# A new front part for a state-space and feed-forward kernel on eight cores

## The edit

- The context and the input weights are loaded in halves (`k`), each with its own semaphore. The gate input `xg_sb` is issued after both halves have landed, as are the biases `dt_b` and `d_skip`. The projection goes over `k` outside and blocks inside. 9 warming matmuls stand ahead of it in place of 14.
- `u_sb` now holds twice u (v times 1 + tanh(v/2)); the halves move into the x_proj weights, `d_skip` and delta times u.
- The diagonals of the convolution are one VectorE instruction in place of 8, the decode table is one in place of 16 and stands behind the first two blocks of u, and the diagonals of `d_skip` are ScalarE's.
- The VectorE convolution finishes block 2 before block 3; u goes in the order 2, 3, 0, 1.
- Softplus goes block by block; ln follows each exp directly (with bias 1), from the table set that holds both. Tables are loaded by hand.
- The gating of z stands behind the scans of state 0, and its turning and copies follow in state 1. `decode(1)` stands behind the skip product.
- `b_rows` can be loaded once the projection is done (the buffers were laid out anew), and `load_idx(3)` follows the second of them.

```diff
-        XP_ORDER = (2, 3, 0, 1)
-        U_ORDER = (0, 2, 3, 1)
-        WARM = 14
+        XP_ORDER = (2, 0, 3, 1)
+        U_ORDER = (2, 3, 0, 1)
+        V_COUNT = {2: 1, 3: 2, 0: 4, 1: 6}
+        WARM = 9
...
@@ sync
-            sp.dma_start(ctx_sb[:], ctx_t.rearrange("(k p) l -> p k l", p=P)).then_inc(S["ctx_loaded"], 16)
-            sp.dma_start(win_sb[:], win_t.rearrange("(k p) e -> p k e", p=P)).then_inc(S["win_loaded"], 16)
-            sp.dma_start(xg_sb[:], x_gate.rearrange("(s p) h -> p s h", p=P)).then_inc(S["xg_loaded"], 16)
+            for k in range(KM):
+                sp.dma_start(ctx_sb[:, k, :], ctx_t[k * P:(k + 1) * P, :]).then_inc(in_loaded[k], 16)
+                sp.dma_start(win_sb[:, k, :], win_t[k * P:(k + 1) * P, :]).then_inc(in_loaded[k], 16)
...
+            sp.wait_ge(in_loaded[KM - 1], 32)
+            sp.dma_start(xg_sb[:], x_gate.rearrange("(s p) h -> p s h", p=P)).then_inc(S["xg_loaded"], 16)
             load_idx(0)
             load_idx(1)
             load_idx(2)
-            load_idx(3)
...
@@ scalar
-            cast(0)
-            act.wait_ge(S["vec_loaded"], 64)
-            act.activation(neg_a[:], neg_a[:], ACT.Exp).then_inc(S["setup_act"], 1)
...
-            cast(1)
-
-            for et in U_ORDER:
+            for i, et in enumerate(U_ORDER):
                 if et < CONV_PE:
                     act.wait_ge(S["v_ready"], et + 1)
-                    v = bank[CONV_BANK[et]][:]
+                    act.activation(delta[:, et, :], bank[CONV_BANK[et]][:], ACT.Identity, bias=vec[:, 0, et:et + 1])\
+                        .then_inc(S["vh_ready"], 1)
+                    act.activation(v_tanh[:, et, :], bank[CONV_BANK[et]][:], ACT.Tanh, scale=0.5,
+                                   bias=cb_half[:, et:et + 1]).then_inc(S["vh_ready"], 1)
                 else:
                     act.wait_ge(conv_step[et - CONV_PE], KC)
-                    v = delta[:, et, :]
-                act.activation(v_half[:, et, :], v, ACT.Identity, scale=0.5, bias=cb_half[:, et:et + 1])\
-                    .then_inc(S["vh_ready"], 1)
-                act.activation(v_tanh[:, et, :], v, ACT.Tanh, scale=0.5, bias=cb_half[:, et:et + 1])\
-                    .then_inc(S["vh_ready"], 1)
+                    act.activation(v_tanh[:, et, :], delta[:, et, :], ACT.Tanh, scale=0.5).then_inc(S["vh_ready"], 1)
+                if i == 1:
+                    cast(0)
...
+            act.preload_act_table_set("natural_log_exp_and_others")
+            act.wait_ge(S["halves_ready"], 3)
+            for et in range(ET):
+                act.mul(d_diag[:, et, :], ident, d_half[:, et:et + 1]).then_inc(S["skip_diag"], 1)
             act.wait_ge(S["xdbl_ready"], 1)
             act.copy(xdbl[:], bank[6][0:NX, :]).then_inc(S["xdbl_copied"], 1)
+            cast(1)
...
                 act.activation(v_half[:, et, :], v_half[:, et, :], ACT.Exp, scale=-1.0).then_inc(S["exp_ready"], 1)
+                act.wait_ge(S["exp_ready"], et + 1)
+                act.activation(du[:, et, :], v_half[:, et, :], ACT.Ln, bias=1.0).then_inc(S["ln_ready"], 1)
...
-            for et in range(ET):
-                act.wait_ge(S["t_ready"], et + 1)
-                act.activation(du[:, et, :], du[:, et, :], ACT.Ln).then_inc(S["ln_ready"], 1)
-            for s in range(IN_SCAN):
-                copy_units(s)
-                cast(s + 2)
-            act.wait_ge(S["ud_ready"], TT)
+            copy_units(0)
+            cast(2)
+            act.wait_ge(S["ct_ready"], 1)
             for r in range(DEC_RING):
                 decay(r)
             for tt in range(TT):
+                act.wait_ge(S["ud_ready"], tt + 1)
                 act.copy(acc_d[:, tt, :], bank[TURN_BANK[tt]][:]).then_inc(S["ud_copied"], 1)
-
-            act.wait_ge(S["zn_ready"], ST)
-            act.activation(z_tanh, zn, ACT.Tanh).then_inc(S["ztanh_ready"], 1)
+            copy_units(1)
+            cast(3)
+            act.preload_act_table_set("exp_and_others")
...
                 if n == 0:
+                    act.wait_ge(S["zn_ready"], ST)
+                    act.activation(z_tanh, zn, ACT.Tanh).then_inc(S["ztanh_ready"], 1)
+                if n == 1:
                     for tt in range(TT):
                         act.wait_ge(S["gzt_ready"], tt + 1)
                         act.copy(gz[:, tt, :], bank[TURN_BANK[tt]][:]).then_inc(S["gz_copied"], 1)
...
@@ vector
+            def take(i):
+                et = U_ORDER[i]
+                dve.wait_ge(S["vh_ready"], V_COUNT[et])
+                dve.scalar_tensor_tensor(u_sb[:, et, :], v_tanh[:, et, :], 1.0, delta[:, et, :],
+                                         ALU.add, ALU.mult).then_inc(S["u_ready"], 1)
...
+            take(0)
+            take(1)
+            dve.wait_ge(step, 12)
+            dve.tensor_tensor(table[:].rearrange("p q (two c) -> p (q two) c", two=2),
...
             planes(0)
...
+            take(2)
+            take(3)
...
+            def rounding(et):
                 dve.wait_ge(S["exp_ready"], et + 1)
-                dve.tensor_scalar(du[:, et, :], v_half[:, et, :], 1.0, None, ALU.add).then_inc(S["w_ready"], 1)
+                dve.tensor_scalar(v_tanh[:, et, :], v_half[:, et, :], 1.0, None, ALU.add).then_inc(S["w_ready"], 1)
...
+            rounding(0)
             for et in range(ET):
...
+                if et + 1 < ET:
+                    rounding(et + 1)
+                finish_delta(et)
+                if et:
+                    delta_u(et - 1)
+            delta_u(ET - 1)
...
-            dve.wait_ge(S["ztanh_ready"], 1)
-            dve.scalar_tensor_tensor(zn, z_tanh, 1.0, zn, ALU.add, ALU.mult).then_inc(S["gz_ready"], 1)
             for n in range(DS):
                 scans(n)
+                if n == 0:
+                    dve.wait_ge(S["ztanh_ready"], 1)
+                    dve.scalar_tensor_tensor(zn, z_tanh, 1.0, zn, ALU.add, ALU.mult).then_inc(S["gz_ready"], 1)
                 for s in range(SCAN_STEPS[n], SCAN_STEPS[n + 1]):
                     planes(s)
...
@@ tensor
-            pe.wait_ge(S["ctx_loaded"], 16)
-            pe.wait_ge(S["win_loaded"], 16)
-            for et in XP_ORDER:
-                for k in range(KM):
+            for k in range(KM):
+                pe.wait_ge(in_loaded[k], 32)
+                for et in XP_ORDER:
                     m = pe.matmul(bank[3 + et][:], win_sb[:, k, et * P:(et + 1) * P], ctx_sb[:, k, :],
                                   start=(k == 0), stop=(k == KM - 1))
```

More of the change, by code:

```diff
@@ L103, in mamba_ffn @@
         vec = sb("vec", [P, 3, ET])
-        cb_half = sb("cb_half", [P, ET])
+        halves = sb("halves", [P, 2 * ET + 1])
+        cb_half, d_half, keep_half = halves[:, 0:ET], halves[:, ET:2 * ET], halves[:, 2 * ET:2 * ET + 1]
         consts = sb("consts", [P, 2 * P + 2])
@@ L112, in mamba_ffn @@
         lut_hi16 = sb("lut_hi16", [P, NPAIR], F16)
-        lut_hi = sb("lut_hi", [P, NPAIR])
-        lut_lo = sb("lut_lo", [P, NPAIR])
+        lut_parts = sb("lut_parts", [P, PLANES, 2])
         table = sb("table", [P, PLANES, P], F16)
@@ L133, in mamba_ffn @@
         with ExitStack() as before:
-            ctx_sb = sb("ctx_sb", [P, KM, L], stack=before)
-            win_sb = sb("win_sb", [P, KM, DI], stack=before)
             xpad = sb("xpad", [P, ET, L + KC - 1], stack=before)
@@ L146, in mamba_ffn @@
             xdbl = sb("xdbl", [NX, L], stack=before)
+            sb("pad", [P, 564], stack=before)
+            ctx_sb = sb("ctx_sb", [P, KM, L], stack=before)
+            win_sb = sb("win_sb", [P, KM, DI], stack=before)
         with ExitStack() as scanning:
@@ L186, in mamba_ffn @@
         idx_loaded = [sem(f"idx_loaded{i}") for i in range(2)]
+        in_loaded = [sem(f"in_loaded{k}") for k in range(KM)]
         conv_step = [sem(f"conv_step{i}") for i in range(2)]
@@ L245, in _ @@
             sp.wait_ge(S["b_stored"], 16)
-            sp.wait_ge(S["u_ready"], ET)
-            sp.wait_ge(S["zn_ready"], ST)
-            sp.wait_ge(S["ctt_ready"], 1)
+            sp.wait_ge(S["xp_ready"], ET)
             for g in range(NGRP):
@@ L257, in _ @@
                     .then_inc(b_loaded[g % 2], 16)
+                if g == 1:
+                    load_idx(3)
             for s in range(SCAN_STEPS[DS - 2 * GRP], NS - 2):
@@ L273, in _ @@
             pool.wait_ge(S["consts_loaded"], 16)
+            pool.tensor_scalar(keep_half, keep, 0.5, 1.0, ALU.mult, ALU.mult).then_inc(S["halves_ready"], 1)
+            pool.wait_ge(S["cb_loaded"], 16)
+            pool.tensor_scalar(cb_half, vec[:, 0, :], 0.5, 1.0, ALU.mult, ALU.mult).then_inc(S["halves_ready"], 1)
+            pool.wait_ge(S["proj_loaded"], 32)
+            pool.tensor_scalar(xproj_sb[:], xproj_sb[:], 0.5, 1.0, ALU.mult, ALU.mult).then_inc(S["proj_half"], 1)
+            pool.wait_ge(S["vec_loaded"], 48)
+            pool.tensor_scalar(d_half, vec[:, 2, :], 0.5, 1.0, ALU.mult, ALU.mult).then_inc(S["halves_ready"], 1)
```

(84 more changed lines are left out.)

22 lines of the change are left out of this document (13 added, 9 removed).

## The computation

```python
x = jnp.einsum('ed,bld->bel', in_proj_w, hidden_states)          # 256 -> 512 channels
xc = causal depthwise convolution of x, 4 taps, conv_w
u = jax.nn.silu(xc + conv_b[None, :, None])
x_dbl = jnp.einsum('ke,bel->bkl', x_proj_w, u)                   # dt_lo, B, C: 16 rows each
delta = jax.nn.softplus(jnp.einsum('er,brl->bel', dt_proj_w, dt_lo) + dt_proj_b[None, :, None])
A = -jnp.exp(A_log)
# per time step, 16 states for each channel
dA = jnp.exp(d_t[..., None] * A)
state = state * dA + (d_t * u_t)[..., None] * B_t[:, None, :]
y_t = jnp.einsum('ben,bn->be', state, C_t)
# after the scan
y = y + D[None, :, None] * u
y = y * jax.nn.silu(z)                                           # z = layernorm(x)
# then: x = x + y;  x = x + down(silu(gate(n)) * up(n)), n = layernorm(x)
# gate, up and down: w = lut[idx]
```

## The kernel as it stood

| measure | before |
|---|---|
| median of 3 runs | 279.1 us (278.78 to 279.84) |
| profiled execution, its time | 279.56 us |
| profiled execution, span of the slowest core (core 7) | 277.4 us |
| VectorE (DVE) busy | 240.4 us, 87% |
| TensorE (PE) busy | 219.7 us, 79% |
| ScalarE (ACT) busy | 189.2 us, 68% |
| GpSimd (POOL) busy | 93.8 us, 34% |
| moved in the first two of 40 slices (6.9 us each) | 137 and 267 GB/s |
| chain that ended last, by engine | DVE 58%, PE 20%, issue 8%, ACT 8%, DMA 3% |

### Its profile

How to read it: one execution, slowest core, us unless ns; L and a number is a source line. 1 busy time by engine, 2 the same in 40 slices (tenths; PEclk the granted TensorE clock), 3 DMA queues, 4 the chain that set the end, 5 groups by cost and what they waited for, 6 DMA issues and landing times.

```text
span 277.4 us, 3319 instructions; the slowest of 8 cores (271.2 to 277.4 us)
## 1 busy us (share of the span) xinstructions
PE 219.7 (79%) x1086; PEld 116.6 (42%) x1086; DVE 240.4 (87%) x472; ACT 189.2 (68%) x304; POOL 93.8 (34%) x49
## 2 busy tenths in 40 slices
PE   6499995069898789878987878878607999699992
PEld 2143233044343334333433444332205888377760
DVE  0498999899999999999999999988889899987522
ACT  0139599465688947994699588978898999831310
POOL 0000260608428853776376747371410000000000
PEclk9799979557999999999999997999756989799997
DMA  5934009500852956867839299852000000000002
GB/s 137 267 97 151 5 12 195 212 0 0 227 154 63 256 136 159 240 160 199 226 121 251 51 227 228 187 117 76 0 1 0 4 0 2 0 0 2 0 0 78
DMA packets 12945, 29.41 MB, mean 106 GB/s; under 512 B 4320, under 2 KB 4448, under 8 KB 12928
## 3 DMA queue, kind: packets, MB, share of 16 engines
q1 hardware_dynamic: 7984, 21.40, 25.2%
q0 software_dynamic: 2016, 7.60, 15.1%
q10 hardware_dynamic: 2928, 0.19, 0.7%
HBM read 22.60 MB, written 0.56 MB: 83 GB/s over the span
## 4 chain that ended last, share of the span: by engine, by line
DVE 58%; PE 20%; issue 8%; ACT 8%; DMA 3%; DVEq 0%; POOL 0%; SPq 0%; POOLq 0%; ACTq 0%
DVE plane L579 23%; DVE h L649 21%; PE bank L910 6%; PE bank L925 5%; DVE pair L708 5%; DMA win_sb<-in_win_t 3%; PE bank L817 3%; PE bank L806 3%; PE bank L825 1%; ACT idx_s L366 1%; ACT wd L358 1%; PE bank L888 1%; DVE v_half L620 1%; ACT v_half L414 1%; DVE stats L606 1%
## 5 line engine op out<-in xcount | busy, mean ns | idle before, releaser
L806 PE MATMUL bank<-plane,table 128*128 128x512 f16 (+1 forms) x432 | 111.0, 395 | 15.7 <-ACT w_gu L354 11.2
L299 POOL TENSOR_TENSOR h<-du,b_rows 128x2048 f32<-128x2048 f32 x15 | 68.1, 4539 | 61.2 <-DVE plane L579 50.1
L579 DVE TENSOR_SCALAR plane<-idx_s 128x1024 f16<-128x1024 int16 (+1 forms) x216 | 74.0, 417 | 1.7 <-ACT idx_s L366 1.7
L806 PEld LDWEIGHTS bank<-plane,table 128*128 128x128 f16 x432 | 41.7, 101 | 78.9 <-DVE plane L579 23.3
L649 DVE TENSOR_TENSOR_SCAN h<-bank,h 128x512 f32<-128x512 f32 x64 | 72.9, 1201 | 0.0
L375 ACT ACTIVATE bank<-delta,neg_a 128x512 f32<-128x512 f32 x64 | 41.8, 687 | 31.5 <-DVE h L649 31.5
L910 PE MATMUL bank<-xt_hi,w_gu 128*128 128x256 f16 (+1 forms) x176 | 40.2, 278 | 0.2 <-ACT xt_lo L507 0.2
L910 PE MATMUL bank<-xt_lo,w_gu 128*128 128x256 f16 (+1 forms) x176 | 40.1, 278 | 0.0
L366 ACT ACTIVATE idx_s<-idx_in,consts 128x1024 int16<-128x1024 int32 (+1 forms) x27 | 30.8, 1142 | 1.1 <-DMA idx_in<-in_idx_dn 1.0
L476 ACT ACTIVATE pair<-bit,lut_s,lut_d 128x512 f32<-128x512 int16 x42 | 30.3, 808 | 0.0
L872 PE MATMUL bank<-consts,h 128*128 128x128 f32 x128 | 22.0, 297 | 7.9 <-DVE h L649 7.3
(11 more groups left out here) (112 smaller groups left out, 209.4 us busy)
## 6 DMA issues: line engine op xcount, KB each, us to landing
idx_in<-in_idx_gu SPq DMA_DIRECT2D x20, 512.0 KB, 5.2
b_rows<-b_scratch SPq DMA_DIRECT2D x8, 512.0 KB, 6.3
acc_d<-y_part POOLq DMA_DIRECT2D x7, 512.0 KB, 8.4
z_t<-y_part POOLq DMA_DIRECT2D x6, 512.0 KB, 7.1
idx_in<-in_idx_dn SPq DMA_DIRECT2D x10, 256.0 KB, 5.3
xg_sb<-in_x_gate SPq DMA_DIRECT2D x1, 1024.0 KB, 12.4
idx_d<-in_idx_dn POOLq DMA_DIRECT2D x1, 768.0 KB, 12.2
idx_in<-in_idx_gu SPq DMA_DIRECT2D x2, 384.0 KB, 6.0
```

The costliest lines, as they stand in the source:

```text
L299: pool.tensor_tensor(h[:, n % HSLOTS], du[:], b_rows[:, g % 2, n % GRP:n % GRP + 1, :].to_broadcast([P, ET, L]), ALU.mult).then_inc(S["db_ ...
L579: dve.tensor_scalar(plane[:, s % 2, q, 0:w], idx_s[:, s % 2, 0:w], float(q), None, ALU.is_equal).then_inc(S["planes_ready"], 1)
L806: m = pe.matmul(bank[DEC_BANK[k % 3]][:, 0:w], table[:, q, :], plane[:, s % 2, q, c:c + w], start=(q == 0), stop=(q == PLANES - 1))
```

## Measured

The kernel now needs 2.9% less time.

The changed kernel takes 270.63 us (median of 4 runs, 270.01 to 271.11); the kernel before, run beside it, takes 278.94 us (278.47 to 279.84). The ratio is 0.971, with a 95% interval of 0.9685 to 0.9734: 8.3 us less. Two of the later executions ran in a slower state, with some cores at a lower granted clock (276.29 us with the index tile moved, 282.67 us with the input part alone), and are left out of the comparisons.

The account below looks back on a forecast made before the run. VectorE was taken as nearly always busy from the first scan to about 200 us. Front part 5 us plus gating 4.4 us make 9.4 us, less 0.3 us taken back: 270.0 us, between 266.5 and 274.0 us.

Parts of the forecast that it names:

- the gating: Between first state and first scans: moved behind the scans, gating costs about 1.3 us, without the 1.24 us wait; 4.4 us less.
- the front part: Ahead of the first state: projection starts near 6 us, 5 us sooner, and convolution, softplus and first state follow; 5 us booked.
- Scans that start earlier end the kernel earlier by the same amount: From first scan to about 200 us VectorE is nearly always busy, so an earlier scan ends the kernel earlier by almost as much.
- The first half of the step: At the projection: inputs there at about 7 us instead of 10.83, first halves earlier, so it starts near 6 us.
- Holding the gate input back: At the input loads: without 1 MB of gate input sharing transfers, inputs should be there at about 7 us instead of 10.83.
- The 0.3 us taken back: Deducted from the 9.4 us sum for chained convolution steps and ScalarE's later gate copies.
- The strongest way to the other side: Waiting for halves, the clock falls, the 8.80 us projection doubles, ScalarE stalls first scans; about 281 us; slower: 0.03.

Follow-up runs that it names:

- the index tile moved: The changed kernel with the first index tile loaded ahead of the gate input instead of behind it: 271.24 us (median of three executions), ratio 0.972.
- the input part alone: The kernel before with context and weights in halves, projection with k outside, gate input held back, 9 warming matmuls: 277.48 us, ratio 0.994.

## Looking back

### Why the prediction was right, and where it missed

The prediction was 270.0 us, in the range 266.5 to 274.0; 270.63 us was measured. Its direction and its larger gain, the gating, held. The other term, the front part, was too large and went by a path that was not the limiting one. That the total came within 0.7 us is in part luck: the terms measured in the traces add up to 7.3 us (2.9 and 4.4) in the profiled pair, and the mean span of all executions fell by 7.9 us, where 9.1 were forecast; in the kernel's times it was 8.3 us, and where the last 0.4 us come from is open.

**The main cause is the gating of z.** The prediction said that behind the first scans it costs about 1.3 us instead of a wait of 1.24 and 4.43 us, 4.4 us less. Measured: 1.20 us, and the way from the first state to the second state's scans went from 15.02 to 10.60 us, 4.4 us, in the mean of the cores. With this move alone in the kernel before, the time fell from 279.13 to 274.86 us, 4.3 us. The reason given, that GpSimd's state ran beside it, is shown: with the gating left where it was and only GpSimd's second state held back, the same instruction took 1.23 us in the mean instead of 4.31, and the kernel 275.53 us. In the kernel before, on core 7, GpSimd's state ran from 50.59 to 55.08 us and the gating, recorded from 51.74 us, ended at 56.17; on core 0 GpSimd's ended at 52.39 and the gating at 53.47. On all 8 cores the gating ends 1.1 us after GpSimd, as if it had not begun before. (The 4.41 us that the prediction gave for GpSimd's state was only the part of it before 55 us, where the row that it read ends; the instruction took 4.49 us.) The Trainium skill, "SBUF — State Buffer", section "Who interferes with whom", says that a VectorE instruction with two SBUF inputs contends with a GpSimd instruction that reads SBUF, and that the ports the two share are an exclusive lock. By that rule the gating, which reads two SBUF operands and was issued second, waits and the scans, which take one operand from PSUM, do not; the traces agree, with 4.57 us for four scans beside GpSimd and 4.55 with GpSimd idle.

**Scans that start earlier end the kernel earlier by the same amount.** This held: from the second state's scans to the end it is 212.2 us before and after, and 211.6 to 212.7 us in six variants.

**The front was sized wrong: 5 us were booked, 2.9 us came** at the first state, in the mean of the cores of the profiled pair (up to 3.8 us against two other executions with the old front part). The first half of the step was nearly right: the inputs, expected at about 7 us, were in at 8.84 us on the slowest core, their first halves were enough, and the projection starts 4.1 us earlier (9.49 to 5.44 us). What failed is the path: that the earlier projection moves all behind it, while fused and moved set-up gives little and VectorE's work stays the same. VectorE had not been waiting for the projection. In the kernel before it began its set-up when the constants landed, at 9.53 us in the mean, and went straight on into its convolution at 16.06 us on every core, while the first block had been copied at 13.37. Now the constants are there at 6.73 us, 2.8 us earlier, and the set-up takes 3.5 us for 6.5, for in place of 24 small instructions of diagonals and table only one larger one stands ahead of the convolution; of these 5.8 us 1.0 go into a wait for the projected block, so the convolution starts 4.8 us earlier (11.22 us). With the input part alone in the kernel before, the set-up unchanged, it was 2.5 us. Behind the start of the convolution VectorE then got 2.1 us more to do: the table (1.22 us) now stands there, the convolution in chained steps takes 5.65 us for 4.76, softplus by blocks 13.55 us for 12.97 in the mean, the planes 5.8 us for 5.5, against 0.87 us of skip diagonals gone to ScalarE. The stretch from convolution to first state grew from 30.57 to 32.46 us, with waits of 0.9 and 0.7 us in it. So 1.9 of the 4.8 us went back into VectorE's own queue. That VectorE is the limit there is shown by a run in which ScalarE's index cast and A_log, with their waits, stood behind all of u, and VectorE's last two blocks of u ahead of table and planes: VectorE's work was the same, it idled 2.0 us instead of 0.7, the first state came 1.3 us later, and the kernel took 273.51 us.

**Holding the gate input back** was given as the reason for the early start. It is at most a small part of it. With the gate input issued early again, the projection still started at 5.50 us, and the first state 1.2 us later; the kernel took 271.85 us. What remains for the early start are the halves, the projection's outer loop over them and the fewer warming matmuls, which were not tested apart. The input part alone, put into the kernel before, gave 2.0 us (277.48 against 279.5), for there ScalarE's index cast stands ahead of u and waited up to 5.5 us for a tile that queues behind the gate input, and VectorE idled 2.75 us behind its convolution for 0.93. The gating alone (4.3 us) and the input part alone (2.0 us) leave some 2 us of the whole; how they divide between ScalarE's new order, the fused set-up and the table loads out of the way was not separated.

**The 0.3 us taken back** for chained steps and late gate copies was too small for the first, and nothing for the second: the gate copies cost no wait at the second state's scans.

**The strongest way to the other side did not come.** It was a clock that falls in the wait for the first halves, with five warming matmuls fewer, and doubles the projection. The granted clock in the first two slices was 0.9 and 0.9, against 0.9 and 0.7 before, and the projection took 7.1 to 7.8 us on the eight cores, where it had been 7.1 to 9.6 us: TensorE waited 1.55 us behind the warming matmuls on the slowest core, where it had been 5.09 us.

### What to carry to other kernels

When an instruction of VectorE takes three times what others of its shape take, look at what GpSimd does in the same microseconds. Put work with two SBUF inputs where GpSimd pauses, and let work that reads PSUM run beside it.

An earlier input moves a stage only if the fullest engine was waiting for that input. See first what that engine does just ahead of its first instruction of the stage, and add up its work from there to the end of the stage, before and after. Moving another engine's waits can give back no more than the fullest engine idles there: 0.7 us in the mean here, 2.3 us on the slowest core.

When a transfer is held back, see which transfers queue behind it and what stands behind their first reader in program order.

### What the runs showed that was not expected

- A blocked instruction looks busy. In the kernel before, 3.2 of the 4.43 us of gating were waiting for GpSimd, yet they count as VectorE's busy time; only the chain of waits calls 4.32 us there "issue". Most of the 4.9 us of busy time that VectorE lost is such waiting.
- One index tile of 512 KB, issued at 9.28 us right behind 1 MB of gate input, landed 10.46 us later on core 2, and the 32 KB of A_log were not there before 21.4 us. In such a row a small transfer can be the last.
- The same program loads at quite different speeds on the 8 cores: the projection of the kernel before started between 8.22 and 10.96 us. With the inputs in halves it was 4.89 to 6.41 us. The kernel's end did not become as much more even: the slowest core lies 2.3 us above the mean before and 2.2 us after, over all executions.
